# A recommender forward pass on one core: early ScalarE copies and splits spread over steps, one copy moved to VectorE, 10 warm-ups, alternating TensorE order from step 1

### What is the reference?

```python
X  = X_sparse + offsets                        # 1024 x 26 row numbers
fm1 = sum(fm1_emb[X], axis=1) + bias + X_dense @ fm1_dense_W.T + fm1_dense_b
E  = emb_tables[:, X, :];  A = transpose(E, (1, 0, 2, 3))      # [1024, 26, 26, 16]
fm2 = einsum('bijd,ij->b', A * swapaxes(A, 1, 2), triu(ones, 1))
dnn = A.reshape(1024, 10816) + relu(X_dense @ dense_W.T + dense_b)
h  = relu(bn(dnn @ W1.T + b1, g1, beta1))      # 10816 -> 256, statistics over the batch
h  = relu(bn(h @ W2.T + b2, g2, beta2))        # 256 -> 128
y  = sigmoid(fm1 + fm2 + h @ Wout.T + bout)
```

### What does the change do?

ScalarE's copy of tails leaves `keep` and becomes a copy of its own, `keep_tails`, made at the first unit of each field (or right after the tails tile that read the buffer) with its own semaphore; the transpose of a tails tile waits for that one, and the last field has no `keep` any more. For fields 0 to 6 the second copy to kept is made by VectorE (`keep2`). The two copies of field 0 stand two steps apart instead of in one step. Each split of the dense weights (`rest_part`, `rest_rem`) is cut into two halves, one per step, from step 7 on. TensorE runs 10 warm-up matmuls instead of 30 before the first transposes, and steps 1 to 7 run in a new alternating order, `early_step`.

```diff
-REST_PART = (6, 8, 10)
-REST_REM = (7, 9)
+REST_FROM = 7
+KEPT_DVE = 7
+KEPT2_FIRST = (0, 3)
...
 def keeps_at(v):
-    out = []
-    if v == 3:
-        out += [(0, 0), (0, 1)]
+    out = [(0, g) for g in range(2) if v == 3 + 2 * g]
     for f, t in fm2_tiles(v - 1):
-        if (t + 1) % HALF == 0:
+        if (t + 1) % HALF == 0 and f < F - 1:
             out.append((f, t // HALF))
     return out
+
+def first_units(u):
+    kt, g = UNITS[u]
+    kind, f, q = TILES[kt]
+    if kind == "field":
+        return [(f, g)] if q == 0 and (f % NTAIL or f == 0) else []
+    return [(q, g)] if q < F else []
...
-                last = nc.scalar.copy(tails[:, tiles, f % NTAIL, :], gath[:, f % NA, tiles, TAIL:ROW])
                 if f < SQ:
                     last = nc.scalar.copy(kept[:, tiles, f, :, :], src[:, :, SQ:F, :])
-                    if f + 1 < SQ:
+                    if KEPT_DVE <= f < SQ - 1:
                         last = nc.scalar.copy(kept[:, tiles, f + 1:SQ, f, :], src[:, :, f + 1:SQ, :])
...
+            def keep_tails(f, g):
+                tiles = slice(g * HALF, (g + 1) * HALF)
+                nc.scalar.copy(tails[:, tiles, f % NTAIL, :], gath[:, f % NA, tiles, TAIL:ROW]).then_inc(tails_done, 1)
...
-                if s in REST_PART:
-                    rest_part(REST_PART.index(s))
+                if 0 <= s - REST_FROM < 2 * PARTS:
+                    j, h = divmod(s - REST_FROM, 2)
+                    rest_part(j, HALVES[h])
+                if 0 <= s + T_AHEAD < NU:
+                    for f, g in first_units(s + T_AHEAD):
+                        keep_tails(f, g)
...
+            def keep2(f, g):
+                tiles = slice(g * HALF, (g + 1) * HALF)
+                src = gath[:, f % NA, tiles, 0:ROW].rearrange("p b (t d) -> p b t d", d=D_EMB)
+                dve.wait_ge(gathered[f % NA][g], 16 * HALF * (f // NA + 1))
+                if f == 0:
+                    dve.wait_ge(turned, len(GROUPS))
+                nc.vector.tensor_copy(kept[:, tiles, f + 1:SQ, f, :], src[:, :, f + 1:SQ, :]).then_inc(kept2_done, 1)
...
+                if s in KEPT2_FIRST:
+                    keep2(0, KEPT2_FIRST.index(s))
                 if s + T_AHEAD < NU:
                     for f, t in fm2_tiles(s + T_AHEAD):
                         multiply(f, t)
+                        if (t + 1) % HALF == 0 and f < KEPT_DVE:
+                            keep2(f, t // HALF)
...
-                        pe.wait_ge(keep_done, keep_count(b - 1) - 1 + g)
+                        pe.wait_ge(tails_done, 2 * b - 1 + g)
...
+            def early_step(j):
+                u, v = j + D_AHEAD, j + T_AHEAD
+                layer1(j, 0, 4)
+                transpose(v, 0)
+                dense_product(u, 0)
+                transpose(v, 1)
+                dense_product(u, 1)
+                transpose(v, 2)
+                layer1(j, 4, 5)
+                transpose(v, 3)
+                layer1(j, 5, 6)
...
-            stay_warm(30, xps[NPS - 1])
+            stay_warm(10, xps[NPS - 1])
             for j in range(3):
                 transposes(j)
             dense_products(3)
-            for j in range(EARLY_STEPS):
-                layer1(j, 0, 6)
-                if j:
-                    transposes(j + T_AHEAD)
-                dense_products(j + D_AHEAD)
+            layer1(0, 0, 6)
+            dense_products(D_AHEAD)
+            for j in range(1, EARLY_STEPS):
+                early_step(j)
```

More of the change, by code:

```diff
@@ L215, in recommender @@
         left = dense[:, left_at:left_at + 2 * D1C].bitcast(f32)
+        HALVES = (slice(0, D1C // 2), slice(D1C // 2, D1C))
         GROUPS = (("x", 0, HALF), ("d", 0, FIRST_KT), ("x", HALF, NBT), ("d", FIRST_KT, NKT_EARLY))
@@ L252, in recommender @@
         prod_done, keep_done, fm1_done = sem("prod_done"), sem("keep_done"), sem("fm1_done")
+        tails_done, kept2_done = sem("tails_done"), sem("kept2_done")
         acc_done = [[sem(f"acc_done{t}{g}") for g in range(2)] for t in range(NHT)]
@@ L262, in keep_count, with kept2_count @@
         def keep_count(f):
-            return 2 * (f + 1)
+            return 2 * (min(f, F - 2) + 1)
+        def kept2_count(f):
+            return 2 * (min(f, KEPT_DVE - 1) + 1)
         @block.sync
@@ L287, in _ @@
             for j in range(PARTS):
-                sp.wait_ge(part_ready, j + 1)
+                sp.wait_ge(part_ready, 2 * (j + 1))
                 sp.dma_start(parts[j].rearrange("r g c -> (r g) c"), part[0:DR * DXP, j, :]).then_inc(parts_out, 16)
@@ L348, in _ @@
                     pool.wait_ge(t_done, last_unit(old) + 1)
+                    pool.wait_ge(tails_done, 2 * (old + 1))
                     pool.wait_ge(keep_done, keep_count(old))
+                    if old < KEPT_DVE:
+                        pool.wait_ge(kept2_done, kept2_count(old))
                     nc.gpsimd.tensor_copy(fm1[:, old, :], gath[:, old % NA, :, ROW]).then_inc(fm1_done, 1)
@@ L380, in keep @@
                     act.wait_ge(idx_ready, 2)
-                last = nc.scalar.copy(tails[:, tiles, f % NTAIL, :], gath[:, f % NA, tiles, TAIL:ROW])
                 if f < SQ:
                     last = nc.scalar.copy(kept[:, tiles, f, :, :], src[:, :, SQ:F, :])
-                    if f + 1 < SQ:
+                    if KEPT_DVE <= f < SQ - 1:
                         last = nc.scalar.copy(kept[:, tiles, f + 1:SQ, f, :], src[:, :, f + 1:SQ, :])
-                elif f + 1 < F:
+                else:
                     c = f - SQ
@@ L412, in take_x, with rest_part @@
                 nc.scalar.copy(xd[0:SPLIT_K, g * HB:(g + 1) * HB], turn_in[2 * g][0:SPLIT_K, 0:HB]).then_inc(x_ready, 1)
-            def rest_part(j):
+            def rest_part(j, cols):
+                i = 2 * j + HALVES.index(cols)
                 if j == 0:
@@ L418, in rest_part @@
                 else:
-                    act.wait_ge(rest_ready, j)
-                nc.scalar.copy(part[0:DR * DXP, j, :], left[0:DR * DXP, :]).then_inc(part_ready, 1)
+                    act.wait_ge(rest_ready, i - 1)
+                nc.scalar.copy(part[0:DR * DXP, j, cols], left[0:DR * DXP, cols]).then_inc(part_ready, 1)
             act.wait_ge(small_in, 16)
@@ L521, in take_dense, with rest_rem @@
                     dense_ready, 1)
[L523 to L527, removed]
+            def rest_rem(j, cols):
+                i = 2 * j + HALVES.index(cols)
+                dve.wait_ge(part_ready, i + 1)
+                rows = left[0:DR * DXP, cols]
+                nc.vector.tensor_tensor(rows, rows, part[0:DR * DXP, j, cols], ALU.subtract).then_inc(rest_ready, 1)
             offsets = idx[:].rearrange("p f t -> p (f t)")
@@ L559, in multiply @@
                 dve.wait_ge(keep_done, keep_count(f - 1) - 1 + g)
+                dve.wait_ge(kept2_done, kept2_count(f - 1) - 1 + g)
                 def add_up(i, at, width, other, col):
@@ L599, in _ @@
                     chunk += 1
-                if s in REST_REM:
-                    rest_rem(REST_REM.index(s))
+                if 1 <= s - REST_FROM <= 2 * (PARTS - 1):
+                    j, h = divmod(s - REST_FROM - 1, 2)
+                    rest_rem(j, HALVES[h])
+                if s in KEPT2_FIRST:
+                    keep2(0, KEPT2_FIRST.index(s))
                 if s + T_AHEAD < NU:
```

### What does the profiler show before the change?

How to read it: one execution, slowest core, us unless ns; L and a number is a source line. 1 busy time by engine, 2 the same in 40 slices (tenths; PEclk the granted TensorE clock), 3 DMA queues, 4 the chain that set the end, 5 groups by cost and what they waited for, 6 DMA issues and landing times.

```text
span 370.4 us, 6825 instructions
## 1 busy us (share of the span) xinstructions
PE 358.5 (97%) x2172; PEld 281.7 (76%) x2172; DVE 227.3 (61%) x868; ACT 271.4 (73%) x539; POOL 214.5 (58%) x243
## 2 busy tenths in 40 slices
PE   6989799999999999999999999999999999999896
PEld 4767577777777777777777777777777777777675
DVE  4335545545555555655557766677766777777774
ACT  5588997888888778776787676776766766666635
POOL 6777777777777736757466667367765566000000
PEclk9999999999999999999999999999999999999999
DMA  5788787766777746666556576366667479200000
GB/s 153 191 243 252 230 296 219 211 190 190 217 200 204 220 119 169 184 185 190 166 162 180 157 216 205 104 188 185 183 161 215 117 164 169 55 2 2 0 2 0
DMA packets 22449, 60.17 MB, mean 162 GB/s; under 512 B 4962, under 2 KB 5346, under 8 KB 22416
## 3 DMA queue, kind: packets, MB, share of 16 engines
q0 software_dynamic: 13312, 44.42, 44.1%
q1 hardware_dynamic: 8960, 15.33, 14.0%
q10 hardware_dynamic: 144, 0.01, 0.0%
HBM read 58.95 MB, written 0.79 MB: 161 GB/s over the span
## 4 chain that ended last, share of the span: by engine, by line
PE 89%; ACT 5%; DVE 3%; issue 2%; DMA 1%; SPq 0%; ACTq 0%
PE acc L738 64%; PE xps L696 11%; PE xps L719 10%; ACT xhi L445 1%; PE xps L806 1%; PE xps L672 1%; ACT kept L383 1%; DVE xlo L582 1%; DMA kept<-small 1%; ACT xps L434 1%; PE acc L752 1%; ACT kept L385 1%; ACT dense L420 1%; PE acc L831 1%; DVE product L566 0%
## 5 line engine op out<-in xcount | busy, mean ns | idle before, releaser
L356 POOL DMA_INDIRECT gath<-table,idx x208 | 206.4, 992 | 68.9 <-issue 58.4
L582 DVE TENSOR_TENSOR xlo<-xps,xhi 128x512 fp32r<-128x512 f32 x167 | 115.3, 691 | 127.8 <-ACT xhi L445 127.3
L434 ACT ACTIVATE xps<-xps 128x512 f32<-128x512 f32 x170 | 99.4, 585 | 77.2 <-PE xps L696 76.6
L738 PE MATMUL acc<-xhi,whi 128*128 128x512 f32 x334 | 141.0, 422 | 2.1 <-DVE xlo L582 2.1
L738 PE MATMUL acc<-xlo,whi 128*128 128x512 f32 x334 | 139.8, 419 | 0.0
L738 PE MATMUL acc<-xhi,wlo 128*128 128x512 f32 x334 | 131.9, 395 | 0.0
L719 PE MATMUL xps<-identr,gathr 128*128 128x128 f32 x624 | 124.1, 262 | 0.6 <-ACT xps L434 0.6
L445 ACT CAST xhi<-xps 128x512 fp32r<-128x512 f32 x167 | 99.0, 593 | 5.8 <-PE xps L719 5.8
L719 PEld LDWEIGHTS xps<-identr,gathr 128*128 128x128 f32 x624 | 86.9, 141 | 8.6 <-issue 1.3
L696 PE MATMUL xps<-xd,dense 126*128 126x256 bf16 x340 | 79.3, 286 | 1.8 <-DVE xlo L582 1.8
L738 PEld LDWEIGHTS acc<-xlo,whi 128*128 128x128 f32 x334 | 62.7, 188 | 19.1
(11 more groups left out here) (77 smaller groups left out, 130.8 us busy)
## 6 DMA issues: line engine op xcount, KB each, us to landing
wraw<-w1t SPq DMA_DIRECT2D x43, 256.0 KB, 3.7
gath<-table,idx POOLq DMA_INDIRECT x208, 3.8
dense<-parts SPq DMA_DIRECT2D x27, 84.0 KB
parts<-dense SPq DMA_DIRECT2D x3, 255.7 KB, 4.0
dense<-d SPq DMA_DIRECT2D x1, 511.4 KB, 5.9
kept<-small SPq DMA_DIRECT2D x1, 140.0 KB, 2.7
w<-w2t SPq DMA_DIRECT2D x1, 128.0 KB, 6.8
kept<-xs SPq DMA_DIRECT2D x1, 104.0 KB, 2.1
```

The source lines that it names most:

```text
L356: nc.gpsimd.indirect_dma_start(gath[:, f % NA, t, :], None, table, bass.IndirectOffsetOnAxis(ap=idx[:, f, t:t + 1], axis=0)).then_inc(gath ...
L434: nc.scalar.activation(xps[u % NPS][:], xps[u % NPS][:], ACT.Relu).then_inc(relu_done, 1)
L582: nc.vector.tensor_tensor(x_at(xlo, late_lo, u), xps[u % NPS][:], x_at(xhi, late_hi, u).bitcast(f32), ALU.subtract).then_inc(lo_done, 1)
L738: ins = nc.tensor.matmul(acc[t][g][:], weights, moving, start=(kt == 0 and term == 0), stop=(kt == NKT - 1 and term == 2))
```

### How fast was the old version?

| what | value |
|---|---|
| median of 3 runs | 371.26 us (370.42 to 371.9) |
| profiled execution, its own time | 372.17 us |
| profiled execution, span | 370.4 us |
| busy: TensorE, ScalarE, VectorE, GpSimd | 97%, 73%, 61%, 58% of the span |
| TensorE's busy time from 50 to 340 us | all of it |
| granted clock in each stretch to 340 us | 1.00 |
| ScalarE's busy time, 30 to 60 us | 27.3 of 30 us |
| VectorE's busy time, 30 to 60 us | 15.9 of 30 us |
| gather, median from issue to landing | 3.8 us |
| a step in block order, without a wait | 1.92 us (first matmuls start at 26.56 and 28.48) |
| a step in alternating order, without a wait | 2.00 us (first matmuls start at 40.00 and 42.00) |

### What was expected?

The prediction took TensorE, busy 97% of the span, to bound the kernel. From 371.3 us it took gains of 1.5 (start), 3.0 (early steps) and 0.9 (end), added 0.8 of costs, and forecast 366.7 us, range 364.8 to 369.2.

### Faster or slower?

Change in run time: -1.1%.

The kernel after takes 367.18 us (median of 4, 366.78 to 367.85); the kernel before took 371.44 us over its 4 runs of the same comparison. The ratio is 0.9887, 95% interval 0.9866 to 0.9909: 4.2 us (3.4 to 5.0) saved. The profiled execution took 366.98 us, with a span of 365.2 us against 370.4.

What follows compares the result with a forecast made beforehand.

Steps and rivals of the forecast that it cites:

- The early waits: Early steps: of TensorE's 4.5 us behind the xhi/xlo chain and a relu, 3.0 us gained, 1 us of waits left.
- The shorter warm-up: Start: 20 fewer warm-ups could free 2.6 us; with the first transposes also needing the fourth gather, 1.5 us gained.
- New waits for the gather: Early steps: a cost of 0.3 us if the second half of the first gather, unchanged in pace, ends a wait.
- Alternating order: Seven early steps go from block order (1.92 us) to alternating order (2.00), a cost of about 0.5 us.
- The end: Last tails transpose no longer waits 1.0 us for a copy that stood behind the last products: 0.9 us gained.
- The way to no gain, a falling clock: TensorE idle around 11 to 12 us lowers its clock; first steps at double length, some 5 us: about 371.5 us.

### Why the sum came out near, and which of its terms did not hold

The forecast was 366.7 us, made of three gains and two costs; 367.18 us was measured. The main cause of the gain is that ScalarE's early copies and splits no longer hold up the casts and relus that TensorE waits for: with these copies and splits put back as they were, and everything else left as changed, the kernel took 369.98 us, 2.8 us more than the 367.18 with them spread. The total came out near because more of those waits went than was allowed for (3.9 us against 3.0) and no clear cost of the new order showed, which made up for a shorter warm-up that was spent in new waits. That these errors cancel is luck: nothing in the forecast ties one to the other.

**The early waits, forecast as 3.0 us gained: right in cause, and near in size.** TensorE had waited 4.5 us for xlo and a relu behind ScalarE's copies. After the change 0.6 us of that is left, so 3.9 us of waits went, where the forecast had left 1 us of them beside the first unit's. Putting the work back cost 2.8 us, less than the waits. By the traces part of what is freed before 30 us only turns into waiting for the gather: with the work spread the tenth unit waits 1.0 us for it, with the work put back not at all. Moving the second copy of the first seven fields to VectorE was worth 1.2 us of it: with those copies alone back on ScalarE the kernel took 368.37 us, and waits of 0.8 us each appeared where ScalarE was 9.7 and 9.5 of 10 us busy, against 9.3 and 9.4 without them. The copy costs less on VectorE: 768 numbers a partition take 0.55 us there against 0.84 on ScalarE.

The Trainium skill, page "VectorE: DVE Perf Modes", section "The perf-mode tier table", gives a copy of fp32 in SBUF two elements a cycle and a subtraction of two tensors one; the trace agrees, since 768 copied numbers took 0.55 us and a 512-number subtraction 0.69.

**The shorter warm-up, forecast as 1.5 us gained: the failed step.** The forecast looked at the next thing that bounds it, the fourth gather (the last that the first transposes need), and took what was left as gain. The first transposes did move up, from 13.17 to 11.08 us, of which 0.54 us is an earlier start by chance and 1.55 the shorter warm-up (ten warm-ups took 2.05 us, thirty 3.91). But the forecast took the gain to last to the end. The gathers of the following fields arrive at a pace of their own, and the step that failed is to have stopped at the first floor where a second follows 18 us later. With 30 warm-ups in the changed kernel the time is 367.29 us, 0.1 us more and not told from none, and the tenth unit's first transpose starts at 29.73 us without a wait, instead of at 29.70 after 1.0 us of waiting.

**New waits for the gather, forecast as 0.3 us: measured 1.5 us.** This is the mis-sized term, and the same floor seen from the other side. The forecast foresaw only the second half of the first field (0.46 us measured). It did not see the second half of the second field (1.01 us): its last gather was issued at 23.45 us and ended the wait at 29.70, 6.2 us later, where the profile page's median is 3.4 us from issue to landing. The chain of waits of the changed kernel has it as one piece (start us, us):

```profile
23.45 6.21 DMA gath<-table,idx
```

From 22.5 us on the large loads of the dense weights, of a first-layer chunk and of the second layer's weights, 895 KB in all, ran beside it. That they delay it is argued from the order of events; no run moved them.

**Alternating order, forecast as a cost of 0.5 us: no difference clear of the spread.** A step in alternating order is 0.08 us longer, but the early steps wait for the gather anyway. With the early steps back in block order the changed kernel took 367.00 us, within the spread of 367.18; its tenth unit waited 0.84 us for the gather instead of 1.0, and it met one more such wait, 0.46 us at 49.33. By the ratios to the kernel before it is 0.6 us faster (0.9872 against 0.9887), so a cost of 0.5 us is neither shown nor excluded.

**The end, forecast as 0.9 us: 0.4 to 0.75 us by the time, 1.0 us by the wait.** With the last field's tails copied behind the last products again the kernel took 367.93 us, 0.75 more than 367.18 but 0.4 by the ratios to the kernel before (0.9898 against 0.9887), and TensorE's wait of 1.0 us for that copy was back.

**The way to no gain, a falling clock, was real, but in a smaller size and in the other kernel.** The forecast gave it 5 us and little weight. With 10 warm-ups in the kernel before, TensorE in the profiled execution waited 2.25 us for the first field's gather (part of it because the warm-ups began there 2 us earlier than in the profile of the kernel before), its granted clock then read 0.50 for three microseconds, and nine of twelve runs, with a mean clock of 0.992 to 0.994, took about 1.2 us more than the three at 0.997 to 0.999 (median 371.71 against 370.52). That the nine share the fall seen in the one trace is argued from their mean clock. In the changed kernel's profile the clock stayed at 1.00 across gaps of up to 1.0 us; two of its four runs had a mean clock of 0.991 and 0.992 and took 367.85 and 367.38 us, the others 366.98 and 366.78, while all five with 30 warm-ups stood at 0.999 or above. So the shorter warm-up brings nothing that shows on the median. A lower mean clock went with it more often, but not with it alone: of the runs of the kernel before with 30 warm-ups, five of seventeen stood at 0.994 or 0.995. That the shorter warm-up causes it is not shown.

The Trainium skill, page "TensorE: Matmul & The Clock Gate", section "What's actually happening", says that "the default state is throttled, and activity releases the throttle", with 1.2 GHz when idle and 2.4 GHz when busy; the trace agrees with the two levels, 0.50 and 1.00.

The parts put back one by one cost 2.8, 0.75, 0.1 and -0.2 us, 3.5 us together of the 4.2. A gap in this direction is what such a floor would give: with one of the early gains removed, the others reach further before they meet the gather. But 0.7 us is little beside the uncertainty of four differences, so this is argued and not shown.

### What carries over to other kernels?

Where several early gains end at the same later floor, here the arrival of gathered data, price them together against that floor and not each against its own next wait. Look for the first consumer of every later batch and compare its start with the landing, not only that of the first batch. An engine that is over 90% busy in a stretch can be relieved both by reordering and by removing work; here each was worth more than a microsecond (the reordering by subtraction), while a cut of pure filler was worth nothing that could be measured. The busy share alone does not tell whether others wait for it: at 9.3 of 10 us ScalarE held up nothing here, at 9.5 and 9.7 it did.

### What did the runs show of the hardware beside this?

VectorE held up GpSimd's gather instructions. In the kernel after, VectorE's and GpSimd's timelines show a copy and the gather instruction that starts beside it, and then an undisturbed one:

```profile
16.77 0.55 DVE L589 COPY kept<-gath 128x768 f32<-128x768 f32 x1
```

```profile
16.86 1.27 POOL L374 DMA_INDIRECT gath<-table,idx  x1 [0.30 <-issue]
18.44 0.95 POOL L374 DMA_INDIRECT gath<-table,idx  x1 [0.31 <-issue]
```

The instruction took 1.27 us instead of 0.95, and since gathers are issued one after the other, the later ones start 0.3 us later. With VectorE's copies put back on ScalarE the same gather instruction took 0.95 us. But there a later one was held up by a subtraction of two SBUF tensors on VectorE:

```profile
23.00 0.68 DVE L626 TENSOR_TENSOR wlo<-wraw,whi 128x512 fp32r<-128x512 f32 x1
```

```profile
16.85 0.95 POOL L374 DMA_INDIRECT gath<-table,idx  x1 [0.30 <-issue]
...
23.12 1.37 POOL L374 DMA_INDIRECT gath<-table,idx  x1 [0.30 <-issue]
```

In both kernels the gather instruction ended 0.81 us after the VectorE instruction that was under way when it started (18.13 after 17.32, and 24.49 after 23.68). The subtraction that makes xlo reads PSUM and did not do this: in the kernel after, the gather instruction of 22.20 us took 0.95 us though such a subtraction ran from 22.00 to 22.69. The last gather of the second field, the one that the tenth unit waited for, was issued at 22.83 us in the kernel before, at 23.12 with VectorE's copies back on ScalarE, and at 23.45 in the kernel after; with the copies back on ScalarE the tenth unit started at 29.29 us without a wait, instead of at 29.70 after one. So the copies pushed back the floor that the change then met, by about 0.3 us, and chance meetings with other VectorE work did as much.

The Trainium skill, page "SBUF — State Buffer", section "SBUF: two separate sides", says that an fp32 copy within SBUF on VectorE takes a port pair that GpSimd shares, as an exclusive lock, and that a GpSimd instruction which generates DMA descriptors has to wait for it; the trace agrees, with 1.27 us against 0.95.
